# Cross attention: products of the probabilities with V for several key tiles at once, with five buffers of probabilities

**Profile.** One profiled execution on the slowest core, in us unless ns is written; L12 is line 12 of the kernel. 1 busy time (PEld: TensorE's weight loads), 2 busy tenths in 40 slices (PEclk: granted clock), 3 DMA queues, 4 the chain that ended last, 5 costly groups with the idle time before them and its releaser, 6 DMA issues.

```text
span 1266.6 us, 37684 instructions
## 1 busy us (share of the span) xinstructions
PE 1120.0 (88%) x14181; PEld 796.5 (63%) x14182; DVE 868.6 (69%) x1768; ACT 824.3 (65%) x1198; POOL 627.9 (50%) x566
## 2 busy tenths in 40 slices
PE   5489999999999996879998499999999999995644
PEld 3157777777777773348996167777777777764523
DVE  5667777777777766883115767777777777746567
ACT  3167878878778764534443178788787788774644
POOL 4747765777667602421112657667776677401500
PEclk8589999999999997878998599999999999996566
DMA  7999799999999850010115999899999999800000
GB/s 135 136 121 130 116 132 124 124 126 117 130 119 127 103 118 1 1 43 18 50 26 62 139 128 118 132 128 120 128 116 127 122 123 129 94 3 1 1 1 17
DMA packets 143277, 116.72 MB, mean 92 GB/s; under 512 B 47568, under 2 KB 128600, under 8 KB 143192
## 3 DMA queue, kind: packets, MB, share of 16 engines
q1 hardware_dynamic: 143200, 115.68, 68.4%
HBM read 33.26 MB, written 0.52 MB: 27 GB/s over the span
## 4 chain that ended last, share of the span: by engine, by line
PE 79%; DVE 9%; SPq 4%; DMA 3%; issue 2%; ACT 2%; POOL 2%; POOLq 0%; ACTq 0%
PE ps L450 18%; PE ps L422 16%; PE ps L438 15%; PE ps L402 7%; PE ps L396 5%; PE ps L1170 4%; PE ps L1158 4%; DMA arena<-k_parts 3%; SPq L299 2%; PE ps L465 1%; PE ps L428 1%; PE ps L870 1%; SPq L289 1%; PE ps L385 1%; SPq L313 1%
## 5 line engine op out<-in xcount | busy, mean ns | idle before, releaser
L679 DVE TENSOR_REDUCE row_max<-ps 128x1 f32<-128x401 f32 (+1 forms) x1024 | 577.7, 573 | 169.3 <-PE ps L422 145.7
L598 ACT ACTIVATE probs<-ps 128x1024 f32<-128x1024 f32 (+1 forms) x416 | 425.7, 1023 | 99.2 <-PE ps L438 89.5
L422 PE MATMUL ps<-arena,q_max 96*128 96x401 bf16 (+1 forms) x1024 | 349.6, 349 | 30.6 <-DMA arena<-k_parts 22.1
L450 PE MATMUL ps<-probs,v_sb 128*18 128x128 f32 x6656 | 263.5, 276 | 0.7 <-ACT probs L598 0.7
L438 PE MATMUL ps<-q_cur,arena 98*128 98x128 bf16 (+1 forms) x3328 | 256.6, 220 | 0.0
L438 PEld LDWEIGHTS ps<-q_cur,arena 98*128 98x128 bf16 (+1 forms) x3328 | 218.3, 99 | 35.9 <-issue 5.2
L772 POOL TENSOR_TENSOR k_rest<-k_rest,k_parts 128x512 f32<-128x512 f32 (+1 forms) x128 | 123.3, 964 | 186.1 <-ACT k_rest L582 185.8
L450 PEld LDWEIGHTS ps<-probs,v_sb 128*18 128x18 f32 x6656 | 146.6, 97 | 82.5 <-issue 71.5
L422 PEld LDWEIGHTS ps<-arena,q_max 96*128 96x128 bf16 x1024 | 102.5, 101 | 143.0 <-issue 107.7
L612 POOL TENSOR_TENSOR ctx_r<-ctxT,ctx_r 128x512 fp32r<-128x512 f32 x84 | 107.0, 1275 | 135.9 <-ACT ctx_r L606 135.9
L580 ACT ACTIVATE k_parts<-ps,b_k 128x512 bf16<-128x512 f32 (+1 forms) x128 | 76.2, 595 | 98.5 <-PE ps L396 56.2
(11 more groups left out here) (239 smaller groups left out, 1150.6 us busy)
## 6 DMA issues: line engine op xcount, KB each, us to landing
arena<-k_parts SPq DMA_DIRECT2D x576, 128.0 KB, 5.2
ctxT<-in_ctx SPq DMA_DIRECT2D x96, 256.0 KB, 4.3
arena<-in_w SPq DMA_DIRECT2D x16, 256.0 KB, 2.8
arena<-k_parts SPq DMA_DIRECT2D x192, 16.2 KB, 4.1
q_compact<-q_parts SPq DMA_DIRECT2D x24, 128.0 KB, 9.6
ctxT<-in_ctx SPq DMA_DIRECT2D x32, 32.5 KB, 5.9
x_tok<-in_x SPq DMA_DIRECT2D x1, 512.0 KB, 4.1
out<-x_tok SPq DMA_DIRECT2D x8, 64.0 KB, 1.7
```

The source lines that it names most:

```text
L422: nc.tensor.matmul(ps[:, max_bank(u, ahead), 0:n], q_max[b.par][:, p, :, :], k_stack[b.par][0:QROWS, p, c0:c0 + n], start=True, stop=True) ...
L450: last = nc.tensor.matmul(ps[32 * j:32 * j + VW, PVB, 128 * s:128 * s + 128], v_sb[b.par][0:KT[t], t, p, :], probs[0:KT[t], buf_of(b, t), ...
L598: nc.scalar.activation(probs[0:KT[t], buf_of(b, t), :].rearrange("k (a c) -> k a c", a=2), SC[buf_of(b, t)][0:KT[t], :, :], ACT.Exp).then_ ...
L679: nc.vector.tensor_reduce(row_max[:, j, p:p + 1], ps[:, max_bank(u, ahead), 0:MAX_PART[j][1]], axis=AX.X, op=ALU.max).then_inc(s_red, 1)
```

**Old kernel.**

| what | value |
|---|---|
| time, median of 3 runs | 1267.48 us (1266.6 to 1267.88) |
| span of the profiled execution; its own time | 1266.6 us; 1266.6 us |
| TensorE busy, whole span | 1120.0 us (88%) |
| VectorE, ScalarE, GpSimd busy | 868.6, 824.3, 627.9 us |
| TensorE, VectorE, ScalarE busy from 280 to 380 us | 99.73, 76.26, 79.15 us of 100 |
| share of the DMA engines, same stretch | 0.97, at 123 GB/s |
| one row-max reduction on VectorE (x1024) | 573 ns mean |
| K projections (L396) on TensorE start at | 310.93, 317.44, 323.94 us |
| granted clock, 280 to 380 us | 1.00 |

**Task.**

```python
q = split(x_norm @ Wq + bq); k = split(ctx @ Wk + bk); v = split(ctx @ Wv + bv)   # 16 heads of 8
attn = softmax(einsum('bhqd,bhkd->bhqk', q, k) / sqrt(8))     # (16, 16, 64, 1601)
out = einsum('bhqk,bhkd->bhqd', attn, v)
x = x + out.reshape(B, S, 128) @ Wo + bo
# ...
```

**Patch.** The products with V of several key tiles are made one behind the other: tiles 0 and 1 at t = 2, tiles 2 to 4 at t = 5, 5 to 7 at t = 8, 8 to 10 at t = 11, and tiles 11 and 12 at t = 0 of the next batch. `probs` has five buffers in place of two, taken in turn by blocks, and the wait of `act_exp` for its buffer looks back by as many key tiles as the table says. Order and operands of all other work are as before.

```diff
+PV_AT = {2: (0, 1), 5: (2, 3, 4), 8: (5, 6, 7), 11: (8, 9, 10)}
+PV_NEXT = (11, 12)
+PBUFS = 5
+
+PBUF = [n for block in (5, 5, 4, 4, 4, 4) for n in range(block)]
+PBACK = [next(d for d in range(1, 27) if PBUF[(i - d) % 26] == PBUF[i]) for i in range(26)]
...
-        probs = sb("probs", [128, 2, H * S])
+        probs = sb("probs", [128, PBUFS, H * S])
...
+        def pbuf(b, t):
+            return PBUF[13 * b.par + t]
...
-                                        probs[0:KT[t], buf_of(b, t), 128 * p:128 * p + 128],
+                                        probs[0:KT[t], pbuf(b, t), 128 * p:128 * p + 128],
...
-                        if t or not (first and b.off == 0):
-                            pe_PV(pe, b if t else b - 1, (t - 1) % NKT)
+                        if t == 0 and not (first and b.off == 0):
+                            for k in PV_NEXT:
+                                pe_PV(pe, b - 1, k)
+                        for k in PV_AT.get(t, ()):
+                            pe_PV(pe, b, k)
...
-            pe_PV(pe, end - 1, NKT - 1)
+            for k in PV_NEXT:
+                pe_PV(pe, end - 1, k)
...
-            wait(ac, s_PV, nth(13, b, t - 2))
-            nc.scalar.activation(probs[0:KT[t], buf_of(b, t), :].rearrange("k (a c) -> k a c", a=2),
+            wait(ac, s_PV, nth(13, b, t - PBACK[13 * b.par + t]))
+            nc.scalar.activation(probs[0:KT[t], pbuf(b, t), :].rearrange("k (a c) -> k a c", a=2),
                                  SC[buf_of(b, t)][0:KT[t], :, :], ACT.Exp).then_inc(s_E, 1)
```

**Predicted.** TensorE was taken to bound the stretch, busy 99.73 of 100 us. Waits were expected to outweigh the switch savings by some 1.3 us a batch, cut to 0.9, over 28 batches: +25 us, 1292 us, range 1251 to 1310.

**Effect.** New time over old: 1.071, so slower.

The changed kernel took 1356.02 us (median of 4, 1355.64 to 1356.88) against 1267.04 us before, measured beside it: a ratio of 1.071, 95% interval 1.068 to 1.074, so 89 us slower. The prediction had the direction (1292 us, slower) and less than a third of the size.

A forecast was written before the change was run, and what follows sets the result against it.

The forecast's parts named there:

- a switch into and out of the narrow products: Products with V beside narrow transposes on TensorE: going into and out of them costs about 0.2 us.
- the 1.6 us of the prediction: TensorE, per batch: eight of thirteen switch pairs removed save 1.6 us, at most 50 us over 31 batches.
- the leg without its product: K projection to V: the product between was free filler; V still starts 2.4 us after K, so no gain.
- VectorE idles through the block: Maxima around a block: only two can be ahead, the others need about 0.6 us each; another 0.2 us a block.
- forecast to grow by 0.45 us: Each of two K cycles of 6.51 us: V-to-K leg 0.26 us longer, plus 0.2 us for VectorE's maxima.
- forecast at +0.1: The K cycle whose block has two tiles: about +0.1 us.
- The batch's end: Next batch's S waits for VectorE's copy of the maxima with one product less to cover it: about +0.3 us.
- the sum of 1.3 us a batch: Total loss a batch from K cycles and batch's end: some 1.3 us, 0.9 kept for misjudged slack.
- The rival, 1243 us: ScalarE and VectorE catch up within long blocks; about half of 1.6 us stays as gain; faster by over 0.2%: chance 0.20.

**Why the prediction was right in direction and wrong in size.**

- **Main cause of the measured outcome.** More than half of the 89 us comes from where the loop's instructions stand, not from what the loop does. The first pair of batches is written out ahead of a loop over the pairs behind it. The change takes one group of eight products with V out of that first pair, so all of TensorE's code behind it lies a little earlier. With that, TensorE fetches the loop of layer 0 again each time that it goes round: 45 more instruction blocks in five returns, nine for each, and 9.7 us for each, in part at half clock. With eight unused small products put ahead to move the code back, and nothing else altered, the changed kernel took 1308.9 us in place of 1356.0 and fetched 50 blocks in place of 95. The kernel before with 24 such products took 1313.3 us (one run) in place of 1265.8, also with 95 blocks; there the loop of layer 1 was the one fetched anew, and its five returns make 39.5 us of it. The rest, 43 us (1308.9 against 1265.8), are waits of TensorE, for ScalarE ahead of V and for VectorE's maxima, that the products with V had covered, less what the fewer switches save. With both waits relieved (blocks between K and V, reductions over half of the columns) it was 1253.4 us.
- **The step that failed.** The prediction (1292 us, range 1251 to 1310) was a sum of waits and switches per batch, times 28 batches. It had no term for going round the loop; that changing how many instructions stand ahead of a loop can cost anything was not thought of. The missing term measured 47 us. Without it the changed kernel took 1308.9 us, inside the range, though near its top; the waits too were put too low.
- **TensorE bounds the attention, and a switch into and out of the narrow products costs about 0.2 us.** Right: a block of three takes 1.44 us to the next start against 3 x 0.57 before, and two entries of 0.08 us go with it, so 0.43 us for two switches. For the eight switches fewer a batch that makes the 1.6 us of the prediction.
- **V still starts 2.4 us behind the K projection, as it waits for ScalarE's two readings, so the leg without its product gains nothing.** Right: V started 2.3 to 2.4 us behind K. With the code moved back and the blocks put between the K and the V projection, where they fill this wait, the time was 1282.2 us in place of 1308.9.
- **VectorE idles through the block and then holds the maxima to about 0.6 us each.** Right in kind: with the code moved back and the reductions over half of the columns it was 1291.6 us in place of 1308.9. The time from the second K projection of a batch to the third was forecast to grow by 0.45 us and grew from 6.50 to 6.95 us; that from the first to the second was forecast at +0.1 and came to that.
- **The batch's end: +0.3 us forecast.** Too small. The stretch from the third K projection to the next batch's first, which held one of those cycles and the end (+0.75 us by the forecast), grew by 0.9 us. Some of it is the wait for VectorE's copy of the maxima, 13.2 us in all for both layers, about 0.5 us a batch. The rest is open. The stretch's own work did not grow: it holds eight products with V in three blocks, an estimated 8 x 0.46 + 3 x 0.2 = 4.3 us, where it held seven apart, 7 x 0.65 = 4.6 us.
- **Cutting the sum of 1.3 us a batch to 0.9 for slack.** Wrong: 1.48 us was measured, and the uncut sum nearly held. Waits less savings made 43 us (1308.9 against 1265.8), where the prediction had 25.
- **The rival, 1243 us by waits under 0.3 us a cycle.** Did not come. What it would need shows with the code moved back, the blocks between K and V and the reductions halved: 1253.4 us, 0.9% below the kernel before. The two edits gave 27 and 17 us apart but 55 together, as behind each wait the other came to stand.

The Trainium skill, "Runtime: NRT & Kernel Launch", section "Instruction fetch mechanics", says that TensorE holds 128 KiB of instructions, filled in 16 KiB blocks, and that a taken branch to a place that is not held must first fetch it. The traces agree with the blocks (0.82 MB in 50 packets) and with a fetch after the branch; the nine blocks for each return are one more than 128 KiB. The same section calls what is held "the current 2-page window"; for TensorE's loop these traces show otherwise. In the kernel before, layer 0 goes round five times with no packet on q8 between 175 us and 447 us, though the code up to there was taken in at a block about every 8 us, six or seven by that for the 53 us of a pair. The measurement decides here.

**What to carry to other kernels.**

Before counting what a new order saves, look at what each removed piece was covering: a product that costs 0.57 us is free where the instruction behind it cannot start until another engine is done, as V could not until 2.4 us after K. Grouping such pieces takes the cover from the gaps where they no longer stand. In a kernel with a long hardware loop compare the instruction queue's blocks and the time of a pass from one run to the next: when they jump, a few unused instructions ahead of the loop tell the place of the code from the work in it. And judge an experiment on two waits that lie behind each other by removing both, since either alone understates what they hide.

**What the runs showed of the hardware that I had not expected.**

- A loop of some 53 us of TensorE's work runs without fetching (50 blocks in all) or fetches nine blocks in each pass (95), depending on how many instructions stand ahead of it. One group of eight products fewer ahead was enough for layer 0 (the changed kernel), while the loop of layer 1, moved by about as much, was not hit; 24 products more hit layer 1 and not layer 0.
- A return that must fetch stops TensorE twice, for 5.6 and for 2.7 us at 251 us in the changed kernel, and the work behind it runs at the lower clock level: eight score products took 1.01 us in place of 0.61, and the granted clock was 0.50 from 254.6 to 259.0 us and 0.88 over 180 to 280 us, in place of 1.00. Together 9.7 us a return in the changed kernel, 7.9 us in the kernel before with its code moved.
- The profile names no releaser for such a stop, or a wrong one: twice it is put down to GpSimd's q_max (5.1 us of waiting at 317 us), whose place in the order was as before; with the code moved back by eight small products q_max was the same and the stop was gone.
